# A windowed-attention and feed-forward block with adaptive layer norm: the setup ahead of the tile loop rebuilt

### Which function is being tuned?

```python
def reference(x, Wq, bq, Wk, bk, Wv, bv, Wo, bo, W, b, lora_down, lora_up, down_aux, up_aux, c, wmod):
    # x: (8, 2048, 512) fp32; one batch entry per core; heads are not split (einsum over all 512 columns)
    mod = (silu(c) @ wmod).reshape(8, 6, 1, 512)
    sa, ca, ga, sb, cb, gb = (mod[:, i] for i in range(6))
    ga = (2 * (ga >= 0) - 1) * maximum(abs(ga), 0.25)      # gb the same
    h = layernorm(x) * (1 + ca) + sa
    q, k, v = h @ Wq + bq, h @ Wk + bk, h @ Wv + bv
    # windows of 128 rows starting every 64 rows: softmax(q k^T / sqrt(32)) v in each window,
    # the windows' outputs added at their rows and divided by how many windows hold the row
    x = x + ga * (windows(q, k, v) @ Wo + bo)
    h = layernorm(x) * (1 + cb) + sb
    lilora_weight = up_aux @ (lora_up @ (lora_down @ down_aux))
    return x + gb * (h @ W.T + b + h @ lilora_weight.T)
```

### What was edited?

Setup is rebuilt; the arithmetic of the pipeline stays.

- The query and key weights are split by one wide copy on ScalarE and one wide subtraction on VectorE for each 128 rows, and so are the value and output weights; before, each pair was split in two halves and GpSimd did one of the two subtractions.
- Loads come in another order: four tiles of x and two parts of the value and output weights ahead of the first modulation matrix; tiles 4 to 7 in a row; the matrices of the modulations alternate between two buffers. The value and output weights land in another part of `x_sb`, the folded product is copied out of its banks to `x_sb` (`take_vo`), and it is gated there later.
- Tiles 0 to 3 and 4 to 7 are normed and transposed as two groups. A bank holds one 128-row chunk of four tiles, so one ScalarE instruction modulates 128x512. GpSimd makes the low parts of the second group, VectorE those of the first.
- The four projections of the first group run at once in four banks, chunk by chunk, ahead of the pipeline, which now begins at step 0.
- The two low-rank factors, the row of the second gate and their splits move into step 0, their product to step 1; the modulation sums CB and SB are computed in steps 0 and 1 (before: steps -2 and 0).

The diff, cut ("..." marks what is left out):

```diff
-        vo_w = sb("vo_w", [P, 2, CH, D], F32R)
-        ff_w = sb("ff_w", [P, 2, CH, D], F32R)
+        vf_w = sb("vf_w", [P, 2, 2, CH, D], F32R)
+        vo_w, ff_w = vf_w[:, 0], vf_w[:, 1]
...
+        QK_AT, VO_AT, EV_AT = RING, GROUP, 3 * GROUP
+        qk_raw = x_sb[:, QK_AT:N, :].rearrange("p (j w) n -> p j w n", w=2)
+        vo_raw = x_sb[:, VO_AT:VO_AT + 2 * CH, :].rearrange("p (j w) n -> p j w n", w=2)
+        vo_ev = x_sb[:, EV_AT:N, :]
+        mod_0, mod_1 = stage[:, 0], stage[:, 1]
+        wt_sb = mod_0
...
-        m_banks = bank_s, bank_x, bank_u, bank_t2
-        vo_banks = bank_s, bank_v, bank_o, bank_y
-        first_n = n1, n2, n1, n2
-        first_t1 = bank_t1, bank_x, bank_t1, bank_x
-        first_h = (h1, h2) * GROUP
-        ff_banks = bank_o, bank_t2, bank_o, bank_o
+        m_banks = bank_x, bank_u, bank_t2, bank_s
+        vo_banks = bank_s, bank_v, bank_y, bank_o
+        u_first = vo_banks
+        group_n = n1[:], n2[:], as_row(h1[:]), as_row(h2[:])
+        group_t = bank_t1, bank_x, bank_u, bank_t2
+        group_h = junk[:], soft_row
+        FIRST = 2 * GROUP
+        ff_banks = bank_o, bank_t2, bank_x, bank_o
...
+                def load_vo(j):
+                    sp.dma_start(vo_raw[:, j], vo_t[j]).then_inc(in_vo[j], 16)
                 for w in (1, 0):
                     sp.dma_start(qk_raw[:, 0, w], qk_t[0][:, w]).then_inc(in_first[w], 16)
                 for j in range(1, CH):
                     sp.dma_start(qk_raw[:, j], qk_t[j]).then_inc(in_qk[j], 16)
-                load_mod(CA, stage[:, 0])
                 for t in range(GROUP):
                     load_x(t)
-                load_mod(SA, stage[:, 1])
+                load_vo(0)
+                load_vo(1)
+                load_mod(CA, mod_0)
+                sp.wait_ge(qk_lo, 2)
+                load_vo(2)
+                sp.wait_ge(qk_lo, 3)
+                load_vo(3)
+                load_mod(SA, mod_1)
+                sp.wait_ge(mod_made, summed[CA])
+                load_mod(GA, mod_0)
+                sp.wait_ge(vo_lo, 2)
+                for t in range(GROUP, 2 * GROUP):
+                    load_x(t)
+                sp.wait_ge(mod_made, summed[SA])
+                load_mod(GB, mod_1)
+                sp.dma_start(down_sb, down_aux).then_inc(in_down, 16)
+                sp.dma_start(upT_sb, up_auxT).then_inc(in_up, 16)
                 sp.dma_start(ld_cols[:], down_cols).then_inc(in_lora, 16)
                 sp.dma_start(lu_cols[:], up_cols).then_inc(in_lora, 16)
-                for j in range(CH):
-                    sp.wait_ge(wq_lo, j + 1)
-                    sp.wait_ge(wk_lo, j + 1)
-                    sp.dma_start(vo_raw[:, j], vo_t[j]).then_inc(in_vo[j], 16)
-                    if j == 1:
-                        sp.wait_ge(mod_made, summed[CA])
-                        load_mod(GA, stage[:, 0])
-                load_x(GROUP)
-                load_x(GROUP + 1)
-                sp.wait_ge(wv_lo, 2)
-                sp.dma_start(down_sb, down_aux).then_inc(in_down, 16)
-                sp.wait_ge(wo_lo, 2)
-                sp.dma_start(upT_sb, up_auxT).then_inc(in_up, 16)
-                load_x(GROUP + 2)
-                load_x(GROUP + 3)
+                sp.dma_start(r1_row[:], bo.partition_broadcast(P)).then_inc(in_bo, 16)
                 sp.wait_ge(mod_made, summed[GA])
-                load_mod(GB, stage[:, 0])
-                sp.dma_start(r1_row[:], bo.partition_broadcast(P)).then_inc(in_bo, 16)
                 sp.dma_start(wt_sb, wT.rearrange("(c p) n -> p c n", p=P)).then_inc(in_wt, 16)
-                sp.wait_ge(wv_lo, CH)
-                sp.wait_ge(wo_lo, CH)
-                load_x(N - 1)
-                sp.wait_ge(mod_made, summed[GB])
-                load_mod(CB, stage[:, 0])
-                sp.wait_ge(lora_made, 2)
-                load_x(DOWN)
-                load_x(UP)
                 sp.wait_ge(row_made, ROW_GA)
                 load_x(GA_REP)
                 sp.wait_ge(z_row_made, 1)
                 load_x(Z_REP)
-                sp.wait_ge(mod_made, summed[CB])
-                load_mod(SB, stage[:, 0])
+                sp.wait_ge(lora_made, 1)
+                load_x(DOWN)
+                sp.wait_ge(mod_made, summed[GB])
+                load_mod(CB, mod_1)
+                sp.wait_ge(lora_made, 2)
+                load_x(UP)
+                sp.wait_ge(vog_lo, 1)
+                load_x(EV_AT)
                 sp.wait_ge(row_made, ROW_GB)
                 load_x(GB_REP)
+                sp.wait_ge(mod_made, summed[CB])
+                load_mod(SB, mod_1)
                 sp.wait_ge(lora_split, 2)
                 load_x(LORA_UP)
...
+                def transpose_group(t):
+                    pe.wait_ge(n1_made, t + 1)
+                    own = chunk(t % GROUP)
+                    for k in range(CH):
+                        last = pe.transpose(group_t[k][:, own], group_n[t % GROUP][:, chunk(k)], ident[:])
+                    last.then_inc(t1_made, 1)
...
                 pe.wait_ge(silu_taken, 1)
-                transpose_n1(0)
-                transpose_n1(1)
-                value_weights(0)
-                pe.wait_ge(m_lo, CH)
-                for w, o in ((HI, bank_t2), (LO, bank_u)):
+                pe.wait_ge(m_lo, CH - 1)
+                for t in range(GROUP):
+                    transpose_group(t)
...
+                for j in range(CH):
+                    pe.wait_ge(vo_lo, j + 1)
+                    if j == 0:
+                        pe.wait_ge(m_lo, CH)
+                    for n in range(CH):
+                        if j == 0 and n == 2:
+                            pe.wait_ge(ub_set, 2)
+                        last = three(vo_banks[n][:], lambda w: vo_w[:, w, j, chunk(n)], lambda w: ff_w[:, w, j, :],
+                                     j == 0, j == CH - 1)
+                        if j == CH - 1:
+                            last.then_inc(vo_made, 1)
+                for k in range(CH):
+                    pe.wait_ge(g_lo, k + 1)
+                    for t in range(GROUP):
+                        if k == 0:
+                            pe.wait_ge(vo_taken, t + 1)
+                        last = three(u_first[t][:], lambda w: m_w[:, w, k, chunk(t)],
+                                     lambda w: hT[:, w, k, HALF:HALF + GROUP * P], k == 0, k == CH - 1)
+                        if k == CH - 1:
+                            last.then_inc(u_made, 1)
+                    if k == 1:
+                        row_from(ga_rep, bank_t1, rep_made, ROW_GA, row_made)
+                    if k == 2:
+                        row_from(z_rep, bank_x, z_rep_made, 1, z_row_made)
+                        pe.wait_ge(ones_made, 1)
+                        pe.wait_ge(z_step, 3)
+                        pe.matmul(bank_u[:, 0:2], ones[:], kap_parts[:], start=True, stop=True).then_inc(kap_summed, 1)
+                pe.wait_ge(row_taken, ROW_GA)
+                pe.wait_ge(z_row_taken, 1)
                 pe.wait_ge(kap_taken, 2)
-                row_from(ga_rep, bank_u, rep_made, ROW_GA, row_made)
-                value_weights(3)
+                for t in range(GROUP, 2 * GROUP):
+                    transpose_group(t)
...
                         last.then_inc(s_made, 1)
                     if s == 0:
-                        transpose_n1(T1)
+                        pe.wait_ge(pool_init, 2)
+                        pe.wait_ge(vog_lo, CH)
+                        values(0)
+                        pe.wait_ge(g_hi, 2 * CH)
+                        pe.wait_ge(in_lora, 16 * 2)
+                        pe.wait_ge(in_down, 16)
+                        pe.matmul(bank_t2[0:LORA, :], ld_cols[:], down_sb, start=True, stop=True).then_inc(lora_made, 1)
+                        pe.wait_ge(in_up, 16)
+                        pe.matmul(bank_x[0:LORA, :], lu_cols[:], upT_sb, start=True, stop=True).then_inc(lora_made, 1)
+                        row_from(gb_rep, bank_o, rep_made, ROW_GB, row_made)
                         row_product(bv_rep, lambda w, j: ff_w[:, w, j, :], bank_y[:], bvo_made)
+                    if s == 1:
                         ff_weights(0)
                         ff_weights(1)
+                        ff_weights(2)
...
+                def modulate_group(g, k):
+                    if k == 0:
+                        act.wait_ge(t1_made, GROUP * (g + 1))
+                    if g == 0 and k == 0:
                         act.wait_ge(one_added, 1)
                         act.wait_ge(mod_made, summed[SA])
-                    elif t > 1:
-                        before = t - 2 if t < RING else t - 1
-                        act.wait_ge(h1_lo, before + 1)
-                        if copies(before):
-                            act.wait_ge(copy_lo, copied(before))
-                    modulate(dst, src, CA, SA, h1_made)
-                    act.wait_ge(h1_made, t + 1)
-                    if t >= RING:
```

(193 more changed lines are left out.)

452 lines of the change are left out of this document (155 added, 297 removed).

### What did one profiled run look like?

How to read it: one execution, slowest core, us unless ns; L and a number is a source line. 1 busy time by engine, 2 the same in 40 slices (tenths; PEclk the granted TensorE clock), 3 DMA queues, 4 the chain that set the end, 5 groups by cost and what they waited for, 6 DMA issues and landing times.

```text
span 303.8 us, 3916 instructions; the slowest of 8 cores (293.2 to 303.8 us)
## 1 busy us (share of the span) xinstructions
PE 269.1 (89%) x1244; PEld 221.1 (73%) x1244; DVE 246.3 (81%) x536; ACT 144.7 (48%) x388; POOL 137.6 (45%) x134
## 2 busy tenths in 40 slices
PE   7995849990989399999999999999999997988985
PEld 6674637770968287888788888888888886866764
DVE  2699796899899868989898988976776778788674
ACT  3734915880434363636364555554343543545431
POOL 3724643694277627163443526272332415443541
PEclk9998859998788768888888888888888899999999
DMA  7999429801410000000010000001000000100011
GB/s 173 319 318 336 149 67 279 259 20 30 177 35 4 35 0 0 37 1 35 0 38 33 2 35 2 35 1 38 0 35 35 2 35 0 37 36 0 35 38 69
DMA packets 10680, 21.07 MB, mean 69 GB/s; under 512 B 1294, under 2 KB 1550, under 8 KB 10660
## 3 DMA queue, kind: packets, MB, share of 16 engines
q1 hardware_dynamic: 10372, 20.82, 21.3%
q10 hardware_dynamic: 288, 0.01, 0.1%
HBM read 16.63 MB, written 4.19 MB: 69 GB/s over the span
## 4 chain that ended last, share of the span: by engine, by line
PE 54%; DVE 26%; DMA 9%; ACT 6%; issue 3%; POOL 1%; SPq 0%; DVEq 0%; ACTq 0%
DVE stage L810 8%; DMA x_sb<-wv_wo 4%; PE bank_o L310 4%; PE bank_o L309 4%; PE bank_o L308 4%; PE bank_v L310 3%; PE bank_v L309 3%; PE bank_v L308 3%; ACT soft L746 3%; PE bank_t L516 3%; PE bank_s L308 3%; PE bank_s L310 3%; PE bank_s L309 3%; DMA x_sb<-wq_wk 2%; PE bank_y L308 2%
## 5 line engine op out<-in xcount | busy, mean ns | idle before, releaser
L575 ACT ACTIVATE h<-bank_t,modc 128x128 f32<-128x128 f32 x116 | 43.6, 457 | 16.2 <-PE bank_t L320 11.7
L746 ACT ACTIVATE soft<-bank_s,neg_max 64x128 f32<-64x128 f32 x64 | 22.7, 357 | 46.7 <-DVE neg_max L1018 46.5
L1072 POOL TENSOR_TENSOR h2T<-h,h2T 128x512 fp32r<-128x512 f32 (+1 forms) x16 | 19.6, 1223 | 51.7 <-ACT h2T L567 51.7
L810 DVE CUSTOM_DVE_ANT_0 stage<-stage,r_row 128x512 f32<-128x512 f32 x24 | 32.8, 1420 | 2.9 <-DMA stage<-wmodT 2.9
L1072 POOL TENSOR_TENSOR hT<-h,hT 128x512 fp32r<-128x512 f32 (+1 forms) x20 | 24.8, 1249 | 18.8 <-ACT hT L567 18.8
L309 PE MATMUL bank_v<-vo_w,hT 128*128 128x512 f32 x68 | 28.6, 421 | 0.0
L308 PE MATMUL bank_v<-vo_w,hT 128*128 128x512 f32 x68 | 28.6, 420 | 0.0
L310 PE MATMUL bank_v<-vo_w,hT 128*128 128x512 f32 x68 | 28.5, 420 | 0.0
L1084 POOL TENSOR_TENSOR rstd<-ve,minus_half 128x1 f32<-128x1 f32 x12 | 7.7, 646 | 42.8 <-DVE ve L771 42.8
L308 PE MATMUL bank_s<-hT,uT 128*128 128x256 f32 x64 | 20.5, 320 | 7.1 <-DVE uT L921 7.1
L567 ACT ACTIVATE pT<-bank_s 128x256 fp32r<-128x256 f32 x16 | 6.2, 386 | 41.4 <-PE bank_s L493 41.4
(11 more groups left out here) (263 smaller groups left out, 793.1 us busy)
## 6 DMA issues: line engine op xcount, KB each, us to landing
stage<-wmodT SPq DMA_DIRECT2D x6, 1024.0 KB, 9.0
x_sb<-x SPq DMA_DIRECT2D x16, 256.0 KB, 5.7
out<-x_sb SPq DMA_DIRECT2D x15, 256.0 KB, 2.0
x_sb<-wv_wo SPq DMA_DIRECT2D x4, 512.0 KB, 12.5
x_sb<-wq_wk SPq DMA_DIRECT2D x3, 512.0 KB, 7.6
stage<-wT SPq DMA_DIRECT2D x1, 1024.0 KB, 10.4
x_sb<-wq_wk SPq DMA_DIRECT2D x2, 256.0 KB, 2.8
r_row<-bo SPq DMA_DIRECT2D x1, 256.0 KB, 8.1
```

Source lines behind the costliest of these rows:

```text
L575: last = act.activation(dst[:, k, :], src[:, chunk(k)], ACT.Identity, bias=modc[:, bias, k:k + 1], scale=modc[:, scale, k:k + 1])
L746: last = act.activation(dst[rows, keys], scores[rows, keys], ACT.Exp, bias=neg_max[rows, half + w:half + w + 1], scale=SCALE, accum_out=su ...
L810: dve.tensor_tensor_reduce(src[:, k, :], src[:, k, :], silu_row[:], 1.0, 0.0, ALU.mult, ALU.add, modc[:, kind, k:k + 1]).then_inc(mod_made, 1)
L1072: return pool.tensor_tensor(dst, src, high.bitcast(F32), ALU.subtract)
```

### How long did it take before?

| | |
|---|---|
| time, median of 3 runs | 297.97 us (297.78 to 298.64) |
| profiled execution, slowest of 8 cores | span 303.8 us (cores 293.2 to 303.8 us) |
| TensorE (PE) busy | 269.1 us, 89% of the span |
| VectorE (DVE) busy | 246.3 us, 81% |
| ScalarE (ACT) busy | 144.7 us, 48% |
| GpSimd (POOL) busy | 137.6 us, 45% |
| moved over HBM | 16.63 MB read, 4.19 MB written |
| chain of waits that ended last | PE 54%, DVE 26%, DMA 9%, ACT 6% |

### Did it help?

Run time went up by 1.6%.

| | before | after |
|---|---|---|
| time, median | 297.89 us (297.78 to 298.64, 4 runs) | 302.94 us (302.37 to 303.23, 4 runs) |
| ratio, 95% interval | | 1.0161 (1.0145 to 1.0178) |
| profiled spans of the cores | 293.2 to 303.8 us | 296.3 to 301.4 us |
| PE, DVE, ACT, POOL busy, slowest core | 269.1, 246.3, 144.7, 137.6 us | 252.6, 240.0, 140.6, 119.2 us |

The kernel became 1.6% slower, 5 us, where 15 us less had been forecast. So core 6 is compared here with core 6; its clock is 0.965 in both.

The account below looks back on a forecast made before the run. Two stages were taken to bound the kernel: setup, through VectorE and the loads, then a full TensorE from about 114 us. 18 us gained, 4.5 given back and 1.5 of clock made 15 us less: 283 us, range 275 to 292.

Parts of the forecast that it names:

- Setup gets shorter because matrices come earlier and steps ahead of the first scores go: Setup: first scores at 54 us instead of 76, first row maximum at 62 us instead of 80, 18 us gained.
- A wait of VectorE for GpSimd's splits of the second group of tiles: Setup, after the first scores at 54 us: VectorE waits for GpSimd, so the first row maximum comes at 62 us.
- Steps 0 and 1 give back 4.5 us: Pipeline start: the CB product costs some 2.5 us and the low-rank chain in TensorE's queue 2 us.
- A shorter wait gives back 1 to 2 us of clock: TensorE after the setup wait, at clock 0.79 and 0.69: a shorter wait returns 1 to 2 us, 1.5 in the sum.
- A path to 301 us: Setup and steps 0 and 1: first row maximum gains nothing, TensorE's clock falls, time 301 us; slower was given 0.06.

### Why was the prediction wrong?

**The main cause.** The changed kernel puts the third slice of the low-rank product into the bank that the projection of tile 5 writes next, so TensorE stops in front of this projection until VectorE has summed that slice behind a whole softmax: 7.75 us idle on core 6, with tile 1's softmax transposes 6 us late behind it in TensorE's list. With that slice in another bank, and only the waits changed that belong to the two banks, the kernel took 296.97 us instead of 302.94 us, against 297.89 us before. This one wait makes the difference between a slower kernel and one that is even with the old one (ratio 0.9986, interval 0.9955 to 1.0018).

It does not explain the whole miss: 297 us would still lie outside the range. Between the forecast of 283 us and the measured 302.94 us lie 20 us. About 10 of them are a setup that got less short than forecast, 7.5 are what the first steps of the pipeline gave back beyond the forecast (6 of these are the wait for the bank), and 1.5 are a gain in clock that did not come.

Point by point:

- *Setup gets shorter because matrices come earlier and steps ahead of the first scores go.* Right in kind, but this term of the sum was sized too large. The maximum of the first tile's scores in each row (the first row maximum) was forecast 18 us earlier, at 62 us; it came at 70.0 us on core 6, 8.6 us earlier, and 7.5 us earlier in the mean. VectorE's list was counted at undisturbed lengths and without waits of its own, and it had both. A wait of VectorE for GpSimd's splits of the second group of tiles was forecast; instead the two engines slow each other while GpSimd splits that group and VectorE forms the GB product, as the timeline of core 6 shows, first VectorE, then GpSimd:

```profile
58.70 0.68 DVE L858 CUSTOM_DVE_ANT_0 stage<-stage,r_row 128x512 f32<-128x512 f32 x1
...
59.30 1.78 DVE L858 CUSTOM_DVE_ANT_0 stage<-stage,r_row 128x512 f32<-128x512 f32 x1
```
```profile
58.74 1.80 POOL L1124 TENSOR_TENSOR hT<-junk,hT 128x512 fp32r<-128x512 f32 x1
60.49 1.75 POOL L1124 TENSOR_TENSOR hT<-soft,hT 128x512 fp32r<-128x512 f32 x1
```

  The same VectorE instruction takes 0.68 us alone and 1.78 us beside GpSimd, three times in a row, and GpSimd's takes 1.8 us where others of its form take 1.2. The Trainium skill, page "SBUF — State Buffer", section "Who interferes with whom", says that a VectorE instruction with two SBUF inputs and a GpSimd instruction that reads SBUF exclude each other for a whole instruction. The trace agrees: while both have work, they start in turn, every 1.7 us.

  Earlier in setup VectorE stands idle for a modulated chunk of the first group. ScalarE's list has the copies of the folded value product ahead of that chunk, and they wait for TensorE to finish the product. The waits of core 6 in its first 70 us:

```profile
DVE hT L801 <- ACT hT L614: 6.6, 3, 5.0
ACT x_sb L591 <- PE bank_s L328: 4.3, 1, 4.3
```

  VectorE's wait comes to 6.5 us or more in every core. What each of the two effects is worth in time was not tested.

- *Steps 0 and 1 give back 4.5 us.* This is the step that failed, and its miss turned a gain into a loss. The mean lead of 7.5 us at the first row maximum became a lag of 4.5 us at the fourth, so 12 us went there. I summed the lengths of the moved instructions and gave the low-rank chain 2 us for standing in TensorE's list. What counts is where each moved piece stands in an in-order list and who waits for it: 3.5 us of the 12 are the projection's wait for the bank before the third row maximum, and another 2.7 us are its sequel before the fourth, where the feed-forward product waited for splits that came late. The reuse of the bank, with the wait written beside it, stood in the change and could have been read there.

- *The rest of what was given back.* Of the 12 us, 5.2 went between the first and the second row maximum, where the bank plays no part (24.8 us with either bank, 19.6 in the kernel before). Moving the value split, the CB product and GpSimd's gating inside step 0 won 2.7 us up to the second row maximum, but 1.9 us of time (301.03 us); the remaining 2.5 us were not found. Two splits moved out of step 2 won 1.7 us (301.28 us). With all edits together the kernel took 296.60 us, 0.4 us less than with the bank alone, so behind that wait stand others that take over. The likely next one is TensorE's 4.3 us for a low part of the softmax that VectorE makes after the SB product. This is read from a trace and not tested.

- *A shorter wait gives back 1 to 2 us of clock.* Not seen. The wait in setup shrank, but the new one of 7.75 us took its place: from 96.5 to 113.8 us the granted clock was 0.72 on core 6, and the first matmuls of the projection behind it follow each other every 0.43 us, the 1.2 GHz level, instead of every 0.23 us at 2.4 GHz. In the kernel with the other bank they come every 0.23 us, and the granted clock in the same stretch was 0.82 to 1.00 over its eight cores. The forecast also had less to win than it seemed: the clocks of 0.79 and 0.69 that it started from are those of core 1, whose mean was 0.865; core 6, with a mean of 0.965, had 0.94 and 0.80 in the same windows.

- *The range.* A path to 301 us was named, with the low-rank chain in it, and given 6%. Its number came out nearly right, but by another mechanism: it had the first row maximum gain nothing, and that gained 8.6 us. A loss in the first steps should have weighed more: every microsecond won had to pass through steps in which the change added work to three in-order lists.

- *The slowest core.* Not thought of at all. The time is that of the slowest of eight cores. The new setup hangs on its first loads: cores in which the first matmul of setup's first product is done at 9.0 to 10.7 us instead of about 7 end later, at 298.9 to 301.4 us instead of 296.3 to 297.8 us. With that matmul put off to 14.0 to 16.1 us in every core the changed kernel took 308.58 us, 5.6 us more; the old one, with the same wait, took 300.67 us, 3.3 us more, and among its cores as they were a late start by 4 us left no trace. So the old setup hid part of this spread. Over the timed runs the slowest core is 2.4 us over the mean of the eight after the change, and 1.8 us before it. With the other bank it is 2.9 us: the mean span is 1.6 us less than before (292.4 against 294.0 us), the slowest core's only 0.5 us (295.3 against 295.8 us). So the spread eats most of what that kernel wins.

### What carries over to other kernels?

When work is moved from setup behind the start of a pipeline, don't sum its lengths: go through each engine's list at the new place, and ask for every wait there what else stands behind it. A reused bank is such a wait: here one choice of bank cost 6 us, most of a lead of 7.5. And where the slowest of several cores is the metric, slack between the first loads and the chain is worth something; here a setup without it turned a first load that landed 3.5 us late into 3.4 us of span.

### What did the runs show of the hardware?

- Back-to-back GpSimd work can hold one VectorE instruction for long. In the kernel before, core 1, a modulation product that takes 0.6 us elsewhere takes 6.63 us from 66.06 us on, and GpSimd's timeline has five instructions without a gap from 65.93 to 72.14 us; the same product took 6.7 us in every core:

```profile
65.93 1.29 POOL L1145 TENSOR_TENSOR x_sb<-x_sb 96x512 f32<-96x512 f32 x1
67.19 1.29 POOL L1072 TENSOR_TENSOR hT<-h,hT 128x512 fp32r<-128x512 f32 x1
68.43 3.71 POOL L1096 TENSOR_TENSOR stage<-stage,x_sb 128x512 f32<-128x512 f32 x3
```

  In the changed kernel, at the GB product, the two engines take turns instead, at 1.7 us each. Why they alternate in one place and not in the other, no run here shows.

- When the first load lands differs between the cores of one execution: ScalarE was done with splitting the first query and key part at 4.8 to 5.8 us in some cores and at 7.6 to 9.2 us in others, in the profile of every kernel here without the added wait for loads. Why, no run here shows.
